# Second-stage inputs loaded from the first stage's queue, narrower fills, and a later wait for the masks

### Which function is being tuned?

```python
def _L0_attn_ref(x, ...):                      # first stage ("mixer"), 1 layer
    z = x @ Wz.T;  x = silu(causal_conv(x @ Wx.T))
    b = x @ Wb.T;  c = x @ Wc.T;  dt = softplus(x @ Wdt.T + b_dt)
    y = ssd_scan(x, b, c, dt, -exp(log_a)) + d_param * x
    yn = (y - mean) / sqrt(var + EPS) * gn_w + gn_b
    return (yn * silu(z)) @ Wout.T

def _L0_ffn_ref(x, ...):                       # second stage ("local layers")
    for i in range(6):
        x = attn_layer(shift_tokens(x), Wqkv[i], q_scale[i], k_scale[i], Wo[i]) + x
        x = ffn_layer(shift_tokens(x), ln_g[i], ln_b[i], W1[i], b1[i], W2[i], b2[i]) + x
    return x
def attn_layer(x, Wqkv, qs, ksc, Wo):          # 16 heads of 64, windows of 32
    q, k, v = split(x @ Wqkv)
    q = rotary(l2norm(q) * qs); k = rotary(l2norm(k) * ksc)
    # each window of 32 queries sees its own window and the one before it, masked
    return local_attention(q, k, v) @ Wo

mod = silu(c) @ wmod                           # shifts, scales and gates of each stage
h = layernorm(x) * (1 + ca) + sa;  x = x + ga * _L0_attn_ref(h, ...)
h = layernorm(x) * (1 + cb) + sb;  x = x + gb * _L0_ffn_ref(h, ...)
# third stage: dense attention, then a routed mixture of 8 experts, modulated likewise
```

### Which lines change?

- Two buffers of the first stage, `wmod` and one half of `bcT` (now `bc0`), are allocated around both stages. The mask, rotary, scale and projection tables of the second stage and `xst` lie in them.
- The first stage's queue issues the loads of the second stage's first layer: `amask` and `qkg` once the modulation's products are done, `xst` once the first sequence's state is written, and `rotc`, `rots` and `wqkv` once the scores of the third sequence's scan are done. The second stage's queue begins with `wog`.
- GpSimd fills only the column of ones in `vrow`, and only the piece of `vv` that stands ahead of each first tile.
- TensorE waits for `zeroed` ahead of its first scores instead of its first projection; ScalarE waits for it ahead of its first copy into `vrow`.

```diff
--- before.py
+++ after.py
@@ -77,7 +77,7 @@
                                                        name=nc.get_next_instruction_name()))
 
 
-def mixer(nc, t, XR, X, XA, mod, PS, onesm, ident, epsc):
+def mixer(nc, t, XR, X, XA, mod, PS, onesm, ident, epsc, wmod, bc0, first):
 
     with ExitStack() as ctx:
         def sb(name, shape, kind=F32):
@@ -106,7 +106,6 @@
         grpm = sb("grpm", [P, P])
         tri = sb("tri", [P, P])
         cT = sb("cT", [P, 2, B])
-        wmod = sb("wmod", [P, 2, 6 * D])
         wxz = sb("wxz", [P, 2, INNER])
         convp = sb("convp", [P, FM, TAPS + 1])
         wbc = sb("wbc", [P, 2, FM, SH * SN])
@@ -136,7 +135,7 @@
         acum = sb("acum", [DT, 2, L])
         cols = sb("cols", [P, 2, 3, NT, SH])
         xdt = sb("xdt", [P, 2, NT, INNER])
-        bcT = sb("bcT", [P, 2, 2, PAIRS, L])
+        bcT = [bc0[:].rearrange("p (w m l) -> p w m l", w=2, m=PAIRS), sb("bcT", [P, 2, PAIRS, L])]
         dec = sb("dec", [P, 2, AT[NT]])
         wgt = sb("wgt", [P, 2, AT[NT]])
         ysb = sb("ysb", [P, FM, L])
@@ -221,8 +220,21 @@
                 sp.dma_start(dst[:], t[name]).then_inc(mod_in, 16)
             for dst, name in REST:
                 sp.dma_start(dst[:], t[name]).then_inc(weights, 16)
+
+
             sp.wait_ge(landed, 16 * len(FIRST))
             sp.wait_ge(mod_in, 16 * len(MOD))
+            sp.wait_ge(mod_mm, 1)
+            sp.dma_start(first.amask, t["amask"]).then_inc(first.tables, 16)
+            sp.dma_start(first.qkg, t["qkg"][0]).then_inc(first.qkg_in, 16)
+            sp.wait_ge(h_ready, norm(0, 1) + 1)
+            for tile in range(NT):
+                first.load_x(sp, X, 0, tile)
+            sp.wait_ge(g_mm, STEPS_A * (B - 1))
+            sp.dma_start(first.rotc, t["rotc"]).then_inc(first.tables, 16)
+            sp.dma_start(first.rots, t["rots"]).then_inc(first.tables, 16)
+            for g in range(NG):
+                sp.dma_start(first.wqkv[:, g], t["wqkv"][0, :, g]).then_inc(first.w_in[g], 16)
             sp.wait_ge(weights, 16 * len(REST))
 
         @block.tensor
@@ -310,8 +322,8 @@
                     pe.wait_ge(bc_ready, BC * B)
                 for q in range(2):
                     r = SN * q
-                    mm = pe.matmul(PS[:, scored(k) + q, 0:L - i * P], bcT[r:r + SN, b % 2, 0, m, i * P:(i + 1) * P],
-                                   bcT[r:r + SN, b % 2, 1, m, i * P:L], start=True, stop=True, tile_position=(r, 0))
+                    mm = pe.matmul(PS[:, scored(k) + q, 0:L - i * P], bcT[b % 2][r:r + SN, 0, m, i * P:(i + 1) * P],
+                                   bcT[b % 2][r:r + SN, 1, m, i * P:L], start=True, stop=True, tile_position=(r, 0))
                 mm.then_inc(g_mm, 1)
 
             def outputs(k):
@@ -517,7 +529,7 @@
                 if b >= 2:
 
                     act.wait_ge(g_mm, STEPS_A * (b - 1))
-                act.activation(bcT[:, b % 2, n % 2, n // 2, :], PS[:, bank, :], ACT.Copy).then_inc(bc_ready, 1)
+                act.activation(bcT[b % 2][:, n % 2, n // 2, :], PS[:, bank, :], ACT.Copy).then_inc(bc_ready, 1)
 
             def decay(pair, i):
                 b, m = pair // PAIRS, pair % PAIRS
@@ -890,7 +902,31 @@
                 step(k)
 
 
-def local_layers(nc, t, X, XA, PS, onesm, ident, epsc):
+class FirstInputs:
+
+    def __init__(self, ctx, nc, wmod, bc0):
+        flat = wmod[:].rearrange("p a n -> p (a n)")
+        self.xst = flat[:, 0:L].rearrange("p (i n) -> p i n", i=NT)
+        self.amask = flat[:, L:L + 4 * WIN * 2].rearrange("p (a n) -> p a n", a=2)
+        self.qkg = flat[:, L + 8 * WIN:L + 8 * WIN + 4 * QD].rearrange("p (a k d) -> p a k d", a=2, k=2)
+        n = 3 * GW * NG
+        self.wqkv = bc0[:, 0:n].rearrange("p (g n) -> p g n", g=NG)
+        self.rotc = bc0[:, n:n + 2 * NT * QD].rearrange("p (i k d) -> p i k d", i=NT, k=2)
+        self.rots = bc0[:, n + 2 * NT * QD:n + 4 * NT * QD].rearrange("p (i k d) -> p i k d", i=NT, k=2)
+        self.tables = ctx.enter_context(nc.semaphore("b_tables"))
+        self.qkg_in = ctx.enter_context(nc.semaphore("qkg_in"))
+        self.w_in = [ctx.enter_context(nc.semaphore(f"w_in{g}")) for g in range(NG)]
+        self.xst_in = [ctx.enter_context(nc.semaphore(f"xst_in{i}")) for i in range(NT)]
+
+    def load_x(self, sp, X, b, tile):
+
+        half = D // 2
+        lo = tile * P + PADX - 1
+        sp.dma_start(self.xst[0:half, tile, :], X[0:half, b, lo + 1:lo + 1 + P]).then_inc(self.xst_in[tile], 16)
+        sp.dma_start(self.xst[half:P, tile, :], X[half:P, b, lo:lo + P]).then_inc(self.xst_in[tile], 16)
+
+
+def local_layers(nc, t, X, XA, PS, onesm, ident, epsc, first):
 
     with ExitStack() as ctx:
         def sb(name, shape, kind=F32):
@@ -922,18 +958,15 @@
         BQK, BVP, BF, BS, BO = (0, 1), 2, 3, 4, 6
         HALFB = 256
 
-        amask = sb("amask", [P, 2, SW])
         maskb = sb("maskb", [P, 2, SW], BF16)
         identb = sb("identb", [P, P], BF16)
-        rotc = sb("rotc", [P, NT, 2, QD])
-        rots = sb("rots", [P, NT, 2, QD])
-        wqkv = sb("wqkv", [P, NG, 3 * GW])
-        qkg = sb("qkg", [P, 2, 2, QD])
+
+        amask, rotc, rots, wqkv, qkg, xst = first.amask, first.rotc, first.rots, first.wqkv, first.qkg, first.xst
+        tables, qkg_in, w_in, xst_in = first.tables, first.qkg_in, first.w_in, first.xst_in
         wog = sb("wog", [P, NG, 2, D])
         w1 = sb("w1", [P, 2 * FF])
         w2 = sb("w2", [P, FK, D])
         ffp = sb("ffp", [P, 2, 2 * FK + 3])
-        xst = sb("xst", [P, NT, P])
         qksq = sb("qksq", [P, 2, GH, QD])
         ssr = sb("ssr", [P, 2 * GH])
         lnss = sb("lnss", [P, 2 * GH])
@@ -970,11 +1003,7 @@
         fg = sb("fg", [P, FK, L])
         fa = sb("fa", [P, FK, L])
 
-        tables = sem("b_tables")
         zeroed = sem("b_zeroed")
-        xst_in = [sem(f"xst_in{i}") for i in range(NT)]
-        w_in = [sem(f"w_in{g}") for g in range(NG)]
-        qkg_in = sem("qkg_in")
         wo_in = [sem(f"wo_in{g}") for g in range(NG)]
         w1_in = sem("w1_in")
         w2_in = sem("w2_in")
@@ -1068,15 +1097,6 @@
         @block.sync
         def _(sp):
             HALF = D // 2
-            for dst, name in ((amask, "amask"), (rotc, "rotc"), (rots, "rots")):
-                sp.dma_start(dst[:], t[name]).then_inc(tables, 16)
-
-            def load_x(p, tile):
-
-                b = p % B
-                lo = tile * P + PADX - 1
-                sp.dma_start(xst[0:HALF, tile, :], X[0:HALF, b, lo + 1:lo + 1 + P]).then_inc(xst_in[tile], 16)
-                sp.dma_start(xst[HALF:P, tile, :], X[HALF:P, b, lo:lo + P]).then_inc(xst_in[tile], 16)
 
             def spread_v(u, a):
 
@@ -1107,9 +1127,8 @@
 
             def load_qkg(l):
 
-                if l:
-                    sp.wait_ge(scaled, 2 * l)
-                sp.dma_start(qkg[:], t["qkg"][l]).then_inc(qkg_in, 16)
+                sp.wait_ge(scaled, 2 * l)
+                sp.dma_start(qkg, t["qkg"][l]).then_inc(qkg_in, 16)
 
             def load_qkv(l, g):
                 sp.dma_start(wqkv[:, g], t["wqkv"][l, :, g]).then_inc(w_in[g], 16)
@@ -1153,7 +1172,7 @@
                         sp.wait_ge(ff_new, f + 2 - B)
                     if tile % 2 == 0:
                         sp.wait_ge(v_mm, at(k))
-                    load_x(f + 1, tile)
+                    first.load_x(sp, X, (f + 1) % B, tile)
                 if tile == 2 and f:
 
                     if g < 2 and had(k) and opens(k):
@@ -1167,11 +1186,6 @@
                 if fed is not None and fed % B == B - 1 and fed + 1 < PHASES:
                     load_w2(fed // B + 1)
 
-            load_qkg(0)
-            for g in range(NG):
-                load_qkv(0, g)
-            for tile in range(NT):
-                load_x(0, tile)
             for g in range(NG):
                 load_wo(0, g)
             load_w1(0)
@@ -1346,8 +1360,10 @@
                     if part(k, VALUES[r]) is not None:
                         value(part(k, VALUES[r]), r)
 
-            pe.wait_ge(zeroed, 3)
             for k in range(END):
+                if k == S:
+
+                    pe.wait_ge(zeroed, 3)
                 if had(k):
                     project_qk(k)
                 if had(k - PV):
@@ -1384,6 +1400,8 @@
 
             def v_copy(u):
                 slot, two = u % RING, (u % NT) // 2
+                if u == 0:
+                    act.wait_ge(zeroed, 3)
                 act.wait_ge(v_mm, at(u))
                 if had(u - PT):
 
@@ -1488,8 +1506,10 @@
         @block.gpsimd
         def _(pool):
             pool.memset(tiny[:], NORM_TINY)
-            pool.memset(vrow[:], 1.0)
-            pool.memset(vv[:], 0.0)
+
+            pool.memset(vrow[:].rearrange("p t e (m d) -> p (t e m) d", m=HP)[:, :, QD], 1.0)
+            for slot in range(0, RING, NT):
+                pool.memset(vv[:, slot, 0, :], 0.0)
             pool.memset(qkT[:, :, :, 0:WIN], 0.0).then_inc(zeroed, 1)
 
             def rotate(u):
@@ -1532,7 +1552,7 @@
```

(12 more changed lines are left out.)

### What did one profiled run look like?

The page is one execution under the profiler, slowest core; times in us unless marked ns, Lnnn a source line. Parts: engine busy times, 40 slices in busy tenths (PEclk is TensorE's granted clock), DMA queues, the critical chain, the costliest instruction groups (busy, mean ns, idle before and its releaser), DMA issues. The chain is left out here.

```text
span 2548.7 us, 84910 instructions
## 1 busy us (share of the span) xinstructions
PE 2337.1 (92%) x33704; PEld 1331.2 (52%) x33704; DVE 1830.5 (72%) x4072; ACT 1581.5 (62%) x3942; POOL 1143.3 (45%) x1302
## 2 busy tenths in 40 slices
PE   6998499999999999999999999999999986899988
PEld 2333166666666666666666666666666652333323
DVE  4566488887877888878788787778878763365653
ACT  4765277677677777777767777776776762243433
POOL 1222265555555555555555555555555541032220
PEclk8999699999999999999999999999999996799988
DMA  1000222222222322223222222223222211000000
GB/s 61 0 1 1 66 57 55 52 69 66 53 55 50 84 56 56 53 57 74 55 59 52 65 71 52 54 55 74 59 57 56 46 40 36 0 1 1 5 5 9
DMA packets 200551, 115.89 MB, mean 45 GB/s; under 512 B 31841, under 2 KB 191457, under 8 KB 199905
## 3 DMA queue, kind: packets, MB, share of 16 engines
q1 hardware_dynamic: 200160, 110.45, 18.3%
HBM read 23.22 MB, written 1.05 MB: 10 GB/s over the span
## 5 line engine op out<-in xcount | busy, mean ns | idle before, releaser
L1498 POOL TENSOR_TENSOR qka<-qkc,qks 128x512 f32<-128x512 f32 x384 | 487.6, 1270 | 486.5 <-DVE qks L1551 486.5
L1505 POOL TENSOR_TENSOR qkr<-qka,rnc 128x512 f32<-128x512 f32 x384 | 412.0, 1073 | 57.0 <-POOL rnc L1502 0.3
L1196 PE MATMUL PS<-wqkv,xst 128*128 128x512 f32 x768 | 394.8, 596 | 17.6 <-DMA xst<-X 15.8
L1408 ACT ACTIVATE oT<-PS 128x256 f32<-128x256 f32 x384 | 147.8, 385 | 366.2 <-PE PS L1291 366.2
L1544 DVE TENSOR_TENSOR qkc<-PS,rc 128x512 f32<-128x512 f32 x384 | 263.4, 686 | 119.9 <-ACT qksq L1375 116.1
L1217 PEld LDWEIGHTS PS<-vv,pT 64*32 64x32 f32 x9216 | 128.6, 106 | 306.3 <-issue 303.3
L1551 DVE TENSOR_TENSOR qks<-PS,rs 128x256 f32<-128x256 f32 x768 | 286.5, 415 | 0.0
L1557 DVE TENSOR_REDUCE ssr<-qksq 128x8 f32<-128x512 f32 x384 | 259.5, 676 | 0.0
L1230 PE MATMUL PS<-ident,qkr 128*128 128x128 f32 x1536 | 251.9, 286 | 1.9 <-DVE qks L1551 1.9
L1381 ACT ACTIVATE qkT<-PS 128x512 f32<-128x512 f32 x384 | 228.1, 594 | 19.2 <-PE PS L1230 18.6
L1375 ACT ACTIVATE qksq<-PS 128x512 f32<-128x512 f32 x384 | 223.0, 581 | 11.9 <-PE PS L1196 11.7
(11 more groups left out here) (251 smaller groups left out, 4529.1 us busy)
## 6 DMA issues: line engine op xcount, KB each, us to landing
vv<-vrow SPq DMA_DIRECT2D x768, 65.0 KB, 2.1
vv<-vrow SPq DMA_DIRECT2D x576, 32.5 KB, 1.9
wqkv<-in_wqkv SPq DMA_DIRECT2D x24, 384.0 KB, 3.6
xst<-X SPq DMA_DIRECT2D x192, 32.0 KB, 1.9
fx<-XA SPq DMA_DIRECT2D x48, 128.0 KB, 2.8
vv<-vrow SPq DMA_DIRECT2D x192, 16.2 KB, 1.8
wog<-in_wo SPq DMA_DIRECT2D x24, 128.0 KB, 2.3
w<-in_w SPq DMA_DIRECT2D x6, 341.0 KB, 3.1
```

The costliest lines, as they stand in the source:

```text
L1196: pe.matmul(PS[:, BQK[u % 2], :], xst[:, tile, :], wqkv[:, g, 0:2 * GW], start=True, stop=True).then_inc(qk_mm, 1)
L1498: pool.tensor_tensor(qka[:, slot], qkc[:, slot], qks[:, slot], ALU.add).then_inc(add_done, 1)
L1505: pool.tensor_tensor(qkr[:, slot].rearrange("p a h d -> p (a h) d"), qka[:, slot].rearrange("p a h d -> p (a h) d"), rnc[:, slot].unsqueez ...
```

### What were the times without the change?

| | us |
|---|---|
| time, median of 3 runs | 2554.39 (2553.82 to 2558.89) |
| the profiled execution's own time | 2550.58 |
| span of its profile | 2548.7 |
| TensorE busy | 2337.1 (92%) |
| VectorE busy | 1830.5 (72%) |
| ScalarE busy | 1581.5 (62%) |
| GpSimd busy | 1143.3 (45%) |

### What was expected?

The prediction took TensorE's wait for DMA loads between the first and second stage as the limit to remove: 305.94 - 295.3 = 10.6 us, less 0.3, gives 10.3 us off and 2544.1 us, range 2541 to 2549.

### What happened to the run time?

The edit saved 0.58% of the run time.

| | before | with the change |
|---|---|---|
| median, us | 2554.39 (5 runs, 2549.39 to 2558.89) | 2539.6 (5 runs, 2536.16 to 2544.65) |
| profiled execution's own time, us | 2550.58 | 2539.60 |
| span of its profile, us | 2548.7 | 2537.7 |

The ratio is 0.9942, with a 95% interval of 0.9922 to 0.9962: a gain of 14.8 us, and by the interval of 9.7 to 19.9 us. The two profiled executions differ by only 11.0 us. So there are two things to explain: the 11 us that the traces show, and whether and why the typical times stand further apart.

A forecast was written before the change was run, and what follows sets the result against it.

The forecast's parts named there:

- The wait ends in the loads, the fills come next: Stage boundary: TensorE waits for tables, weights and xst until 305.94 us; vv's 3.56 us fill would otherwise hold back the values.
- The first units at half clock, their cost unchanged: Second stage's start: TensorE at half clock in either kernel (0.50 before, 0.58 in first five us of work), same start-up cost.
- the 0.3 us set aside for them and the code's arrival: Second stage's entry: 0.3 us taken off the 10.6 us gain for VectorE's casts and the code's arrival.
- The second stage only moves, and the first pays nothing for the early transfers: Rest of second stage, pipeline-bound, only moves; in the first stage, the fourth sequence's scan leaves ample time for the loads.
- The rival: Early transfers and moved buffers slow last scan or each of 384 units by 30 ns: 11.5 us, 2556 us; slower 0.03.
- The sum: First projection at 295.3 instead of 305.94 us gains 10.6, less 0.3 gives 10.3 us: predicted time 2544.1 us.

### Why the forecast had the cause right and the size too small

**The main cause.** The change removes a standstill of 10.7 us at the entry into the second stage, and that accounts for most of the 14.8 us by which the medians differ; some 4 us stay unexplained. The first projection used to wait for the loads that the stage's own queue issued; it started 10.89 us after the entry, released by the DMA of `xst`, and now starts 0.19 us after it. Put back by itself, by loading the same data once more and waiting for it (12.67 us from entry to first projection), the standstill brought the time back to 2556.8 us, ratio 1.0008 to the kernel before, with the early loads and narrow fills in place. In a second pair of traces, with the third stage left out of both kernels, the stretch from the entry to the ninth unit was 11.6 us shorter with the change (42.52 less 30.96).

**The wait ends in the loads, the fills come next: right.** The forecast put the wait on the transfer, with the fills behind it. Part of it was the queue's order: 3.7 us passed from the entry until the first piece of `xst` was issued, behind the tables and weights. How much loads in a better order, left in the second stage, would have gained was not tried. The fills and waits changed alone left the start 10.42 us after the entry and the time the same (ratio 0.9995). The loads moved alone brought the start to 5.77 us, held by the fills, and shortened the boundary (the stretch from the entry to VectorE's first operation of the ninth unit, 41.65 us before and 30.94 with the change) by 5.09 us. With the later waits but whole fills the boundary lost 1.08 us of 10.71. So the parts are not additive: narrow fills and later waits together are worth 0.5 us of the boundary (41.65 less 41.18) without the early loads, and 5.6 us (36.56 less 30.94) with them.

**The first units at half clock, their cost unchanged: right.** From the first projection to the ninth unit it takes 30.76 us before and 30.75 with the change. The granted clock was 0.50 before the start in either one, and rose within some 4 us of it. VectorE's casts and table products were over at 296.04, ahead of the first cosines at 297.30, so the 0.3 us set aside for them and the code's arrival was not needed.

**The second stage only moves, and the first pays nothing for the early transfers: right.** The rival was a slower last scan, or 30 ns more for each unit. The 375 units from the ninth to the last took 1742.8 us in both traces. The first stage took 271.64 and 271.67 us from its first product with `wxz` to the entry. Two further traces had another course of the granted clock in it, again alike in both: 275.54 us with the fills and waits changed alone, and 275.56 with the whole change and the third stage left out. So the early loads cost it nothing that shows, and it differs by several us with the clock.

**The sum: wrong in size.** The forecast let the first projection start at 295.3 instead of 305.94 us, took off 0.3 us, and gave 10.3 us, or 2544.1 us with a range from 2541 us. The stretch from the entry to the ninth unit gave 10.7, but the median came out 14.8 us lower, at 2539.6. The step that failed is the one that set everything outside the boundary at nothing and so took the shift read from one trace for the gain in the time. The interval of this first comparison (9.7 to 19.9 us) still holds 10.3; that of the second, with the changed kernel measured once more, does not (12.2 to 21). Over all comparisons the kernel before has a mean of 2553.4 us (44 executions) and the changed one 2538.4 (10): a difference of 15.0 us with a standard error of 1.3, about 4 us beyond the boundary.

The granted clock is where they differ besides. Twice the share below full clock times the time gives 201 us of half-clock time in an average execution before (39 of them have their clock on record), and 179 with the change, 22 us less. Some 11 of these lie in the removed standstill (the stretch from 290 to 310 us has 19 us of half clock before and 8 after, by its granted clock of 0.50, 0.50, 0.50 and 0.58 against 0.50, 0.68, 1.00 and 1.00) and are part of the 10.7 us. The other 11 lie elsewhere. Within the kernel before an execution's time rises by 0.43 us with each us of half-clock time, so 11 us would be worth about 4.8 us, near the 4 that are missing. This is arithmetic on averages and a correlation; no trace shows the place, and it is not shown that the clock is the cause.

**What stays open.** The boundary's saving is shown; the origin of the further 4 us is not. Two runs speak against the early loads as their source. With the standstill put back and the early loads kept, the mean came out 2.3 us above the kernel before on its chip (standard error 1.4) with a boundary 1.8 us longer, and no 4 us were left over. With the loads moved alone 5.1 us were taken from the boundary and the mean fell by only 3.5 (error 1.2). A surplus came only where nearly the whole standstill was gone: with 9.6 us taken the mean fell by 12.1, and with 10.7 by 15.6 (errors 2.0 and 1.8); with 0.5 it fell by 0.0.

The traces narrow the place down without finding it (us by stretch, one execution each):

| kernel | start to entry | entry to ninth unit | ninth to last unit | last unit to end |
|---|---|---|---|---|
| before | 295.1 | 41.65 | 1742.8 | 469.2 |
| narrow fills and later waits alone | 297.7 | 41.18 | 1743.1 | 468.6 |
| whole change, standstill put back | 301.9 | 43.45 | 1743.0 | 470.6 |
| early loads alone | 294.5 | 36.56 | 1743.1 | 470.5 |
| early loads and later waits, whole fills | 299.1 | 32.02 | 1743.2 | 470.7 |
| whole change | 294.3 | 30.94 | 1742.8 | 469.7 |
| whole change, second trace | 292.3 | 30.94 | 1743.3 | 465.7 |

Behind the ninth unit the second stage is the same within some 0.5 us in all of them, so the 4 us are not there. The stretch ahead of the entry ranges over 9.6 us, but it comes before the standstill, which therefore cannot shorten it in the same execution. That leaves the last stretch for an effect of the standstill, and only one of three traces with a short one has it shorter. With the third stage left out the means differed by 11.3 us (error 2.6) and the boundaries by 11.6, which needs no surplus in the first two stages but does not exclude one.

**The range was too narrow.** The three executions of the kernel before that were at hand spanned 5.1 us; 22 on one chip spanned 16.4 (2543.95 to 2560.33). A median of five executions of such a kernel is uncertain by several us, and the 3.1 us between the predicted time and the lower bound did not allow for that.

### What carries over to other kernels?

Where a stage begins with its own loads, read the idle time ahead of its first product and what ended it: the loads can go into the stage before, into buffers that it has done with, if its queue and its DMA engines are idle there. Then look for the next wait in line (here the fills, 5.6 us), as removing the first alone gave only half of the boundary's saving (5.1 of 10.7 us). Before giving a range, look at how far single executions of the kernel spread and how much of them runs at half clock: a small shift of the work can come out larger or smaller in the time than in one pair of traces.

### What did the runs show of the hardware?

- **Single executions scatter with TensorE's granted clock.** Two executions of the changed kernel took 469.7 and 465.7 us from the last unit to the end, with the same 1913 matmuls, at a granted clock of 0.88 and 0.89 (half clock is 1.2 GHz, full 2.4). By twice the share below full clock that is 113 and 102 us of half clock: 10 us less of it with 4 us less time. The Trainium skill, "TensorE: Matmul & The Clock Gate", section "What's actually happening", states that the watching of TensorE's activity runs freely and does not restart with the kernel, so that the moment of a change of clock varies from run to run. These two traces agree with it in that the same instructions ran at different granted clocks; they do not show the reason.
- **A cast on VectorE beside a fill on GpSimd ends with the fill.** With the narrow fills the cast of `ident` took 0.34 us. In both kernels that had the early loads and the whole fills it took 1.90 us; there it started at 294.56 beside the fill of `vrow`, which ran from 294.55 to 296.38, and ended at 296.46. With the two side by side:

```profile
294.55 1.83 POOL L1506 MEMSET vrow<- 128x2080 f32 x1
...
294.56 1.90 DVE L1620 CAST identb<-ident 128x128 bf16<-128x128 f32 x1 [0.33 <-PEq L82]
294.70 1.89 DVE L1621 CAST maskb<-wmod 128x256 bf16<-128x256 f32 x1
```

  The Trainium skill, "SBUF — State Buffer", section "Who interferes with whom", states that casts can take the port pair that VectorE shares with GpSimd, and that the later of the two is then held for the whole instruction of the other. The trace agrees: the cast ends 0.08 us after the fill. In the kernel before it does so too: the cast of `ident` took 1.14 us and ended at 300.50, 0.08 us after the fill of `vv` (296.86 and 3.56 us). With the early loads alone it cost nothing, as the first projection started only at 300.29. With the later waits as well, VectorE's first cosines came 3.31 us after the entry (302.44 less 299.13) instead of 2.97 (297.30 less 294.33), right behind the delayed table products. The rotation that needs them waited for the fills until 304.83 in any case.
